# Softmax of every attention group by query class instead of by batch row, with moved waits and another end, in an eight-core transformer block

### Which function is being tuned?

```python
K = 2.0 * jnp.einsum('chn,hnl->chl', C, jnp.exp(dtA[:, :, None] * ell)).real     # h, 16 x 192 x 512
...
qkv = jnp.einsum('bsh,ph->bsp', layernorm(h), weight_qkv).reshape(b, s, 4, 6 * 128)  # 4 groups: 4 q heads, k, v
scores = jnp.einsum('bsgqd,btgd->bgqst', q, k) / sqrt(128)
attn = softmax(where(causal, scores, min))
h = h + jnp.einsum('bse,he->bsh', einsum('bgqst,btgd->bsgqd', attn, v), weight_proj)
...
scores = softmax(layernorm(h) @ router_weight.T + router_bias)
topk_w, topk_idx = jax.lax.top_k(scores, 8)
h = h + flat * topk_w.sum(-1, keepdims=True) + jnp.einsum('tk,tkh->th', topk_w, expert_bias[topk_idx])  # flat = layernorm(h)
```

### Which lines change?

Scores, maxima, exponentials, reciprocals and normalising of a group go by class of queries: the first 128 queries of both rows (part 0), then the rest of both (part 1), with steps that are each half as large or less. The semaphore `probs` counts three steps in a group in place of two. In `turn_probs` the output products stand ahead of the wait for the second row. Other waits and pieces of work move: the second gram of the weights goes behind the last `ssm`; `store_sub` and `high_weights` are reordered on ScalarE; `low_weights(0)` is done in one piece ahead of the tokens; `values(2)` goes ahead of `bound(2)`; the output factor and the centring of the router weights go from group 0 to group 1; in the end the second tile's share is worked out on VectorE, GpSimd scales its tokens, and one operation of VectorE combines them.

```diff
@@ -98,7 +98,7 @@
     out = [("XX", 0), ("XX", 1)] + [("A0", j) for j in range(QPG + 1)]
     out += [("V", 0), ("XX", 2), ("V", 1)] + [("R0", j) for j in range(QPG + 1)]
     for g in range(NKV):
-        out += [("S", g, b, r) for b in range(2) for r in range(2)]
+        out += [("S", g, b, r) for r in range(2) for b in range(2)]
         if g < NKV - 1:
             out += [("A", g + 1, j) for j in range(QPG + 1)]
         out += [("T", g, i) for i in range(4)]
@@ -375,6 +375,12 @@
         SPLIT_BEFORE = {1: (0, 1), 2: (2, 3), 3: (6, 7)}
         ACT_SQUARES_AFTER = {("R0", 1): (0,), ("R0", QPG): (2,), ("A", 1, 2): (4,), ("A", 1, 3): (6,)}
         DVE_SQUARES_AFTER = {("A", 1, 2): (5,), ("A", 1, 3): (7,)}
+
+        PARTS = (slice(0, QPG), slice(QPG, 6))
+
+        def softmax_step(g, part, b2):
+
+            return 4 * g + 2 * part + b2 + 1
 
         def store_products(queue, n):
             k, m = divmod(n, SUBS)
@@ -557,8 +563,9 @@
                         mm = split_product(b[:, h * S0:(h + 1) * S0], 1, lambda t, l: qT[:, l, b2, h * S0:(h + 1) * S0],
                                            lambda t, r: kT[:, r, b2, 0:S0])
                     mm.then_inc(full, 1)
-                    if g == 0 and b2 == 0:
-                        ready(("R0", QPG))
+                if g == 0:
+                    ready(("R0", QPG))
+                for b2 in range(2):
                     b = take(("S", g, b2, 1))
                     for r2 in range(2):
                         at = QPG * S0 + r2 * P
@@ -568,14 +575,15 @@
 
             def turn_probs(g, between=()):
                 for b2 in range(2):
-                    pe.wait_ge(probs, 2 * g + b2 + 1)
                     if b2 == 1:
                         for j, heads in between:
                             output_group(g - 1, j, heads)
+                    pe.wait_ge(probs, 3 * g + b2 + 1)
                     b = take(("T", g, b2))
                     for h in range(QPG):
                         mm = pe.transpose(b[:, h * P:(h + 1) * P], P0[:, b2, h, :], ident)
                     mm.then_inc(full, 1)
+                pe.wait_ge(probs, 3 * g + 3)
                 b = take(("T", g, 2))
                 for b2 in range(2):
                     for r2 in range(2):
@@ -646,15 +654,14 @@
             pe.wait_ge(re_made, 1)
             bound(0)
             for n in range(NSUB):
-                if n == NSUB - 1:
-                    for c in (2, 3):
-                        pe.wait_ge(w_in[c], 16)
-                    pe.wait_ge(sin_made, NSUB)
-                    gram(gram_bank[1], row_blocks(row_end(1), row_end(NKV - 1))).then_inc(gram_full, 1)
                 ssm(n, range(BLK // 2))
                 if n + 3 < NSUB:
                     wrapped_phases(n + 3)
                 ssm(n, range(BLK // 2, BLK))
+            for c in (2, 3):
+                pe.wait_ge(w_in[c], 16)
+            pe.wait_ge(sin_made, NSUB)
+            gram(gram_bank[1], row_blocks(row_end(1), row_end(NKV - 1))).then_inc(gram_full, 1)
             xx(0)
             xx(1)
             pe.wait_ge(r_in, 48)
@@ -689,8 +696,8 @@
                         output_group(g - 1, TT - 1, range(QPG // 2))
                 turn_probs(g, [(TT - 1, range(QPG // 2, QPG))] if g == NKV - 1 else ())
                 if g == 0:
+                    values(2)
                     bound(2)
-                    values(2)
                 for t in range(BATCH):
                     attend(g, t)
                 if 0 < g < NKV - 1:
@@ -855,19 +862,20 @@
             square_second_rows()
             sine_values(3)
             store_sub(0)
-            high_weights(0)
             sine_values(4)
             store_sub(1)
+            store_sub(2)
             sine_values(5)
-            store_sub(2)
             store_sub(3)
-            for n in range(1, 5):
+            for n in range(3):
                 high_weights(n)
             store_sub(4)
+            high_weights(3)
+            high_weights(4)
             act.preload_act_table(ACT.Exp)
+            store_sub(5)
             for task in TASKS[0:2]:
                 high_part(task)
-            store_sub(5)
 
             def high_parts(tasks_):
                 for task in tasks_:
@@ -884,9 +892,9 @@
 
             high_parts(TASKS[2:INDEX[("S", 0, 0, 0)]])
             for g in range(NKV):
-                for b2 in range(2):
-                    act.wait_ge(neg_max, 2 * g + b2 + 1)
-                    for i in range(6):
+                for part, b2 in ((0, 0), (0, 1), (1, 0), (1, 1)):
+                    act.wait_ge(neg_max, softmax_step(g, part, b2))
+                    for i in range(PARTS[part].start, PARTS[part].stop):
                         t = P0[:, b2, i, :] if i < QPG else P1[:, i - QPG, b2, :]
                         e = act.activation(t, t, ACT.Exp, bias=nmx[:, b2, i:i + 1], scale=alpha[:, min(g, 1):min(g, 1) + 1],
                                            accum_out=sums[:, b2, i:i + 1])
@@ -913,13 +921,6 @@
                 act.wait_ge(eb_full, 1)
                 act.wait_ge(inverted, 1)
                 act.activation(z[:, 0, :], acc[0][:, :], ACT.Copy, scale=small[:, 3, 0:1]).then_inc(scaled, 1)
-
-            def scale_second_experts():
-
-                act.wait_ge(eb_full, 2)
-                act.wait_ge(second_share, 1)
-                act.activation(acc[1][:, :], acc[1][:, :], ACT.Identity, scale=small[:, 3, 1:2],
-                               bias=small[:, 7, 1:2]).then_inc(scaled, 1)
 
             copy_h(0)
             copy_h(1)
@@ -931,7 +932,6 @@
             copy_weights(1)
             router_exps(2)
             copy_weights(2)
-            scale_second_experts()
             store_last(act, 1)
 
         @block.gpsimd
@@ -968,11 +968,15 @@
 
             def normalise(g):
                 for b2 in range(2):
-                    pool.wait_ge(recips, 2 * g + b2 + 1)
-                    pool.tensor_tensor(P0[:, b2], P0[:, b2], rec[:, b2, 0:QPG].unsqueeze(2).broadcast_to([P, QPG, S0]), ALU.mult)
+                    pool.wait_ge(recips, softmax_step(g, 0, b2))
+                    pool.tensor_tensor(P0[:, b2], P0[:, b2], rec[:, b2, 0:QPG].unsqueeze(2).broadcast_to([P, QPG, S0]),
+                                       ALU.mult).then_inc(probs, 1)
+                for b2 in range(2):
+                    pool.wait_ge(recips, softmax_step(g, 1, b2))
                     r1 = rec[:, b2, QPG:6].unsqueeze(2)
                     pool.tensor_tensor(P1[:, :, b2, 0:S0], P1[:, :, b2, 0:S0], r1.broadcast_to([P, 2, S0]), ALU.mult)
-                    pool.tensor_tensor(P2[:, :, b2], P1[:, :, b2, S0:SEQ], r1.broadcast_to([P, 2, S1]), ALU.mult).then_inc(probs, 1)
+                    last = pool.tensor_tensor(P2[:, :, b2], P1[:, :, b2, S0:SEQ], r1.broadcast_to([P, 2, S1]), ALU.mult)
+                last.then_inc(probs, 1)
 
 
             a_im, b_re, b_im = (par[:, i, :] for i in (A_IM, B_RE, B_IM))
@@ -1008,26 +1012,27 @@
             for j in range(BATCH):
                 root(1, f_var, f_rstd, j)
 
-            def share_of(j):
-
-                s = [small[:, i, j:j + 1] for i in range(8)]
-                pool.wait_ge(picked, j + 1)
-                pool.wait_ge(inverted, j + 1)
+            def share_of_first():
+
+                s = [small[:, i, 0:1] for i in range(8)]
+                pool.wait_ge(picked, 1)
+                pool.wait_ge(inverted, 1)
                 own(pool.tensor_tensor(s[5], s[4], s[3], ALU.mult))
-                own(pool.tensor_tensor(s[5], s[5], rstd[:, 1, 1, j:j + 1], ALU.mult))
+                own(pool.tensor_tensor(s[5], s[5], rstd[:, 1, 1, 0:1], ALU.mult))
                 pool.tensor_scalar(s[6], s[5], 1.0, None, ALU.add, ALU.bypass)
-                return pool.tensor_scalar(s[7], mv[:, 1, j, 0:1], s[5], -1.0, ALU.mult, ALU.mult)
+                return pool.tensor_scalar(s[7], mv[:, 1, 0, 0:1], s[5], -1.0, ALU.mult, ALU.mult)
 
             def scale_and_shift(j):
 
                 return pool.tensor_scalar(h2[:, j, :], h2[:, j, :], small[:, 6, j:j + 1], small[:, 7, j:j + 1], ALU.mult, ALU.add)
 
-            own(share_of(0))
+            own(share_of_first())
             root(1, f_var, f_rstd, TT - 1)
             own(scale_and_shift(0))
-            share_of(1).then_inc(second_share, 1)
             pool.wait_ge(scaled, 1)
             pool.tensor_tensor(z[:, 0, :], z[:, 0, :], h2[:, 0, :], ALU.add).then_inc(first_made, 1)
+            pool.wait_ge(second_share, 1)
+            scale_and_shift(1).then_inc(second_added, 1)
             pool.wait_ge(last_share, 1)
             scale_and_shift(TT - 1).then_inc(last_added, 1)
 
@@ -1142,8 +1147,8 @@
             def centre(which, dst, src, j, done):
                 dve.tensor_scalar(dst, src, mv[:, which, j, 0:1], rstd[:, which, 1, j:j + 1], ALU.subtract, ALU.mult).then_inc(done, 1)
 
-            def mask_max(g, b2):
-                for r2 in range(2):
+            def mask_max(g, r2):
+                for b2 in range(2):
```

(82 more changed lines are left out.)

### Where does the old version spend its time?

How to read it: one execution, slowest core, us unless ns; L and a number is a source line. 1 busy time by engine, 2 the same in 40 slices (tenths; PEclk the granted TensorE clock), 3 DMA queues, 4 the chain that set the end, 5 groups by cost and what they waited for, 6 DMA issues and landing times.

```text
span 175.9 us, 3666 instructions; the slowest of 8 cores (174.7 to 175.9 us)
## 1 busy us (share of the span) xinstructions
PE 150.3 (85%) x1358; PEld 99.1 (56%) x1358; DVE 135.6 (77%) x389; ACT 114.6 (65%) x261; POOL 55.4 (31%) x76
## 2 busy tenths in 40 slices
PE   0066959975999979999899999999999997899991
PEld 0013747765988639666456656476546753545750
DVE  2999999999589883999989896677656492357763
ACT  3089796997943248799598982489916497421460
POOL 2540298999130010068000190001700007101381
PEclk9999999998799999999999999999999999999996
DMA  5999993134422059920000000000000000000005
GB/s 86 297 281 332 332 317 115 34 63 91 72 44 56 17 207 264 380 108 0 0 4 0 0 0 4 0 2 2 4 0 0 0 4 0 0 0 0 4 0 179
DMA packets 9569, 14.50 MB, mean 82 GB/s; under 512 B 6928, under 2 KB 7440, under 8 KB 8528
## 3 DMA queue, kind: packets, MB, share of 16 engines
q1 hardware_dynamic: 9296, 14.01, 26.8%
q10 hardware_dynamic: 256, 0.26, 0.5%
HBM read 12.70 MB, written 1.57 MB: 81 GB/s over the span
## 4 chain that ended last, share of the span: by engine, by line
PE 43%; DVE 23%; ACT 15%; DMA 8%; POOL 4%; issue 4%; SPq 0%; DVEq 0%; ACTq 0%; POOLq 0%
PE four L624 14%; PE four L543 11%; PE four L524 5%; DMA H<-ssm_out 5%; ACT P L891 3%; ACT S L785 3%; DVE P L1155 2%; DVE oT L1113 2%; DMA ssm_out<-S 2%; PE four L596 2%; ACT w_arena L797 2%; PE four L711 2%; DVE qT L1134 2%; ACT cosine L773 1%; ACT cosine L771 1%
## 5 line engine op out<-in xcount | busy, mean ns | idle before, releaser
L543 PE MATMUL four<-xT,w_arena 128*128 128x384 f16 (+2 forms) x300 | 40.1, 294 | 0.3 <-DVE xT L1134 0.3
L543 PEld LDWEIGHTS four<-xT,w_arena 128*128 128x128 f16 x300 | 26.8, 98 | 12.7 <-DVE xT L1134 0.6
L624 PE MATMUL four<-wp_arena,oT 128*128 128x512 f16 x144 | 32.6, 379 | 1.5 <-POOL P L975 1.5
L972 POOL TENSOR_TENSOR P<-P,rec 128x512 f32<-128x512 f32 x8 | 9.2, 1150 | 68.0 <-DVE rec L1163 68.0
L891 ACT ACTIVATE P<-P,nmx,alpha 128x128 f32<-128x128 f32 (+1 forms) x48 | 23.8, 499 | 1.0 <-DVE nmx L1159 0.8
L624 PEld LDWEIGHTS four<-wp_arena,oT 128*128 128x128 f16 x144 | 13.9, 98 | 17.3 <-POOL P L975 1.7
L463 PE MATMUL four<-cosine,cp_re 64*64 64x64 f32 x192 | 14.9, 257 | 3.8 <-POOL cp_im L962 3.8
L463 PEld LDWEIGHTS four<-cosine,cp_re 64*64 64x64 f32 x192 | 13.3, 160 | 5.5 <-issue 3.2
L1119 DVE SCALAR_TENSOR_TENSOR w_arena<-w_arena,w_scale 128x1024 f16<-128x1024 f32 (+2 forms) x12 | 16.0, 1344 | 0.4 <-ACT w_arena L797 0.4
L1134 DVE SCALAR_TENSOR_TENSOR PT<-four,PT 128x512 f16<-128x512 f32 (+1 forms) x16 | 9.0, 617 | 8.9 <-ACT PT L827 8.9
L827 ACT ACTIVATE PT<-four 128x512 f16<-128x512 f32 (+1 forms) x16 | 7.6, 546 | 12.1 <-PE four L577 12.1
(11 more groups left out here) (179 smaller groups left out, 302.2 us busy)
## 6 DMA issues: line engine op xcount, KB each, us to landing
wp_arena<-in_wp SPq DMA_DIRECT2D x4, 1024.0 KB, 11.3
w_arena<-in_wq SPq DMA_DIRECT2D x3, 1280.0 KB, 21.1
w_arena<-in_wq SPq DMA_DIRECT2D x1, 2304.0 KB, 14.1
ssm_out<-S SPq DMA_DIRECT2D x10, 64.0 KB, 1.8
H<-ssm_out SPq DMA_DIRECT2D x4, 128.0 KB, 3.4
out<-z SPq DMA_DIRECT2D x2, 256.0 KB, 2.1
tab<-in_phase_constants SPq DMA_DIRECT2D x1, 384.0 KB, 6.5
par<-in_par SPq DMA_DIRECT2D x1, 336.0 KB, 5.0
```

The source lines that it names most:

```text
L543: mm = pe.matmul(b[:, 0:cols.stop - cols.start], w_parts[:, row, l, k, :], xT[:, r, k, cols], start=(l + r + k == 0), stop=(l == 1 and k = ...
L624: mm = pe.matmul(acc[j][:, :], oT[:, l, h, j * P:(j + 1) * P], wp[:, g * QPG + h, r, :], start=(g == 0 and h == 0 and c == 0), stop=(g == ...
```

### What were the times without the change?

| what | value |
|---|---|
| median of 3 runs | 178.61 us (177.88 to 180.29) |
| profiled execution | 178.06 us, span of the slowest core 175.9 us |
| spans of the eight cores | 174.7 to 175.9 us |
| busy share PE / DVE / ACT / POOL | 85% / 77% / 65% / 31% |
| chain that ended last, by engine | PE 43%, DVE 23%, ACT 15%, DMA 8% |
| TensorE busy, 93 to 139 us of the span | 46.00 of 46.00 us |
| TensorE busy, 139 to 155 us | 14.18 of 16.00 us |

### What happened to the run time?

The edit saved 0.93% of the run time.

The changed kernel takes 177.66 us (median of 19 runs, 176.79 to 178.20); the kernel before, timed beside it, 179.76 us (177.88 to 182.42). The ratio is 0.9907 (95% interval 0.9881 to 0.9934): 0.93% faster, about 1.7 us. The medians lie 2.1 us apart; the ratio leaves out executions in which the cores of one die ran slower at a lower clock. The profiled execution took 178.20 us, against 178.06 us for the profiled one before. That is the longest of the changed kernel's times and one of the shortest of the kernel before, so the two profiles serve to compare stages, and the gain is read from all 19 executions of either.

The account below looks back on a forecast made before the run. TensorE was taken to set the pace, with only its short idle gaps to be won. The terms -0.5 - 0.5 - 1.6 + 0.2 = -2.4 us led from about 178.4 us to 176.0 us, range 174.3 to 177.9 us.

Parts of the forecast that it names:

- group 3: Projections to second row's probabilities: TensorE's 1.51 us stand nearly all comes back, with 0.2 us before the first transposes; -1.6 us.
- group 0: VectorE's lateness makes TensorE wait 0.69 us for nrm; values(2) ahead of bound(2) hides part of it; net -0.5 us.
- The failed step: In group 0, VectorE's added scalings and reciprocals cost 0.8 us; moving out output factor and router centring gives about that back.
- The third token tile's wait: Before its transposes on TensorE: the 0.90 us gap should close, the gram makes first transposes 0.4 us later; net -0.5 us.
- The end: VectorE takes the second tile's share, GpSimd scales two tiles in a row; last combination starts perhaps later, +0.2 us.

### Why the prediction came near in group 3 and was wrong about group 0 and the first part

The measured gain is 0.93%, about 1.7 us. Its main cause is the new order of the softmax in group 3, which takes the first 128 queries of both batch rows first (the first class) and then the rest of both (the second class). The time from the projections of group 3, which run within group 2, to the new tokens fell from 43.28 to 41.43 us, by 1.85 us, on every core. Group 0 gave back 0.35 us (20.73 to 21.08 us) and the end 0.12 us (15.50 to 15.62 us). Outside the spans about 0.36 us fell away (2.13 to 1.77 us, medians), of which the class order alone brought 0.3 us; its cause stays open. These four come to -1.7 us, the measured gain, an estimate from rows of several runs; so the first part, up to the attention, brought about nothing in sum. The prediction said -2.4 us, from 178.4 to 176.0 us; the kernel before took 179.76 us beside the changed one. That its total is no farther off is in part luck: a gain outside the spans that it had not in its sum makes up for part of what group 0 and the first part did not bring.

**Group 3, near in size; of its two causes one is enough.** It was forecast at -1.6 us and brought -1.85 us. The prediction named two causes and did not part them: the output products now stand ahead of the wait for the second row, and that row's first class is normalised sooner. Moved alone in the kernel before, the products shortened the stage by 1.25 us. But the class order alone, with the products behind the wait, shortened it by the whole 1.85 us; and in the changed kernel, putting the products back behind the wait changed no stage by more than 0.02 us. GpSimd's rows show why, on the slowest core before and after:

```profile
149.71 0.40 POOL L975 TENSOR_TENSOR P<-P,rec 128x128 f32<-128x128 f32 x1
```

```profile
147.45 2.99 POOL L972 TENSOR_TENSOR P<-P,rec 128x512 f32<-128x512 f32 x2 [18.02 <-DVE rec L1169]
```

Before, TensorE's wait ended with the last operation of the second row, at 150.11 us, 32.9 us after the start of group 3's projections (117.22 us). Now it needs only that row's first class, done at 150.44 us, 31.0 us after that start (119.41 us), and the wait is over by the time that TensorE arrives; what is then not to be waited for can't be saved again.

**Group 0, wrong in sign.** It was forecast at -0.5 us and cost 0.35 us. The failed step set the added steps on VectorE (four scalings of the maxima and four reciprocals in place of two each, 0.8 us) against the work moved out of the group, as if they met at the same point. They don't: TensorE's next need is the bank that VectorE frees with the last low parts of the keys. Start of group 1's projections and that row, before (core 4) and after (core 1):

```profile
71.49 9.91 PE L543 MATMUL four<-xT,w_arena 128*128 128x384 f16 x60
...
82.97 0.62 DVE L1134 SCALAR_TENSOR_TENSOR kT<-four,kT 128x256 f16<-128x256 f32 x2
```

```profile
71.78 9.91 PE L549 MATMUL four<-xT,w_arena 128*128 128x384 f16 x60
...
84.37 0.62 DVE L1139 SCALAR_TENSOR_TENSOR kT<-four,kT 128x256 f16<-128x256 f32 x2
```

The row started 11.48 us after the projections before and 12.59 us after, 1.11 us later; the added steps and a stop of 0.22 us between them make 0.86 us of that, and the rest is that VectorE began the group's maxima 0.25 us later against the projections. The moved work (output factor and router centring, 0.72 us before) stood behind that point. The class order alone cost 1.03 us in this group; the other moves of the change bring 0.68 us of it back.

A second wait was not seen at all, but it costs nothing of its own. GpSimd multiplied the first class of both rows in two operations back to back, 3.91 us for the two, while VectorE squared weights, and TensorE stood 0.75 us for the rest of the probabilities. It then stood 0.88 us for the keys, and without the first wait it would have stood there the longer. On two cores on which TensorE came later (its granted clock had been 0.81 from 63 to 78 us) there was no wait for GpSimd, and it still stood 0.66 and 0.87 us for the keys. The time of such a GpSimd operation depends on its neighbour: in the eleven profiles, on all cores, one of 128x512 took 1.9 to 2.0 us where VectorE's squares or low parts of the output weights ran beside it for over 0.6 us, and 1.04 us everywhere else. The Trainium skill says on its page "GPSIMD Engine Reference", section "1. Specifications", that GpSimd's memory interfaces are shared with VectorE, with contention where VectorE's instruction has two inputs in SBUF; these operations of VectorE have two, and the trace agrees. No run took the squares away, so this share is argued from the durations.

**The third token tile's wait, read off one core.** Forecast at -0.5 us: 0.90 us of idle time closed, less 0.4 us for the gram. The first half failed because the 0.90 us was there on the slowest core alone; core 4 of the same profile had its transposes right behind the products ahead of them, and so had the other six:

```profile
62.16 0.66 PE L532 MATMUL four<-cst,xn 128*128 128x128 f32 x4
```

In its place, cores that kept their clock got from the first state-space product to group 1 in 46.32 to 46.36 us after the change and in 46.2 to 47.7 us (median 46.6 us) before, about 0.3 us less, and the others took 47.6 to 48.7 us, up to 2 us more. And the early eviction of the last product cost more than it brought on most cores that kept their clock: with ScalarE's old order put back whole the third tile did not wait on seven of eight cores either (1.09 us on the eighth), and three of the five cores that kept their clock reached group 1 in 45.65 to 45.82 us (the others in 46.30 and 47.29 us). The rows put this down to the eviction (1.20 us), which no longer stood ahead of the first two tiles' evictions; that run moved other pieces of ScalarE's work too, and the eviction was not moved alone.

**The clock and the slowest core, not in the forecast at all.** The gram is a product of the weights with themselves and needs no coefficients, so ahead of the last state-space product it fills the time in which that product's coefficients are made. Behind it, TensorE stands there, and the gram then sits between that product and the first transposes. Stretches of the slowest core before and after (length, busy us of PE, PEld, DVE, ACT, POOL, PE clock, DMA share, GB/s):

```profile
44.00:46.00 2.00, 2.00 (x31) 1.88 (x28) 1.27 (x2) 2.00 (x3) 0.69 (x1) 0.50 0.74 121
46.00:48.00 2.00, 2.00 (x35) 1.90 (x34) 0.76 (x2) 1.93 (x4) 0.00 (x0) 0.96 0.10 18
```

```profile
44.00:46.00 2.00, 1.40 (x29) 1.21 (x25) 1.97 (x4) 1.10 (x3) 1.99 (x2) 0.52 0.49 108
46.00:48.00 2.00, 0.46 (x9) 0.49 (x11) 1.86 (x3) 1.97 (x4) 0.67 (x1) 0.50 0.11 27
48.00:50.00 2.00, 2.00 (x43) 2.00 (x42) 0.59 (x1) 1.95 (x3) 0.00 (x0) 0.50 0.55 98
```

The clock falls near 42 to 44 us on about half the cores with either order (0.50 is the lower of the two levels, 1.2 GHz). With the gram ahead it was down for 3.4 us each time (25 of 48 cores, six profiles), and on none of 48 cores was it at 0.53 or less in 48 to 50 us. With the gram behind it was down for 6.8 us on 9 of 40 cores, or fell at 47 us, on 3; these are the 12 of 40 with 0.53 or less in 48 to 50 us (five profiles). TensorE had waited up to 3.0 us for the coefficients before it on such cores, but on seven of the twelve only 0.6 to 0.9 us, and on four cores of the changed kernel 1.5 us with no loss of clock, so the length of that wait alone doesn't decide it. The cost is in the rows: on the core of 176.4 us four of the last products' matmuls took 0.48 us, and 0.33 us where the clock was whole; the first transposes were 51.7 to 53.4 us into the span on the changed kernel's four cores with the low clock and 50.1 to 50.5 us on the others. "TensorE: Matmul & The Clock Gate" in the Trainium skill, section "What's actually happening", has the throttled state as the default that activity releases; the trace agrees that the drops to 0.5 come in the part where TensorE keeps waiting, and never in groups 1 to 3 of these profiles. With the gram ahead a late loss is rarer but not absent: 4 of 48 cores lost their clock at 50.9 to 51.8 us, and had spans of 174.9 to 176.8 us. This is why the undisturbed cores of the profile gained (174.7 and 175.0 us before on two cores with no fall near 42 us, 173.7 to 173.9 us after) while the slowest did not (175.9 and 176.4 us). What the gram's place is worth in the metric is not shown: with the gram ahead again the kernel took 178.13 us, ratio 0.9868 (0.9819 to 0.9918) to the kernel before beside it, and the interval overlaps that of the changed kernel. Why the clock falls on one core and not on the next was not settled.

**A second way to a slow core.** With the third eviction ahead of the last sine values, 9 of 48 cores had VectorE wait 1.6 to 2.0 us for these; with the old order none of 40. It costs time without the low clock in 48 to 50 us, too: with the gram ahead again, the four cores with this wait took 48.1 to 48.3 us from the first product to group 1, the four without it 46.3 to 46.9 us. With the gram behind, all five cores with this wait had the low clock in 48 to 50 us, but seven had it without. The expectation that this wait happens only on cores with a low clock until 36 us, and that it causes the later loss of clock, was refuted.

**The end, slightly oversized.** Forecast at +0.2 us, it measured +0.12 us.

### What carries over to other kernels?

Two changes that remove the same wait don't add: before crediting either, work out the wait that the other leaves. A step added to a saturated engine costs at the next point where another engine needs its result, and work taken off it behind that point doesn't pay for it. Where the slowest of eight cores is the metric, read a wait on several cores before counting on it, and when filler work is taken out of a stretch in which TensorE waits, look at the clock of every core.

### What did the runs show of the hardware?

Cores of one execution, with one program, differed by up to 3.8 us (172.9 to 176.7 us, with the gram ahead). 3.1 us of that arose between the first state-space product and group 1 (46.33 and 49.41 us), where the slow core had the lower of TensorE's two clock levels for 6.8 us. Such falls came at different places on different cores. On one chip the granted clock also fell to 0.81, for 15 us at a time on up to four cores of an execution.

Two float32 operations of GpSimd over 128x512 with a broadcast factor took 3.91 us beside VectorE's squares of weights, and one took 1.04 us without them. Of the four squares over 128x1024 the second, beside GpSimd's second operation, took 1.84 us and the others 1.19 to 1.33 us, though the first ran beside GpSimd too.

The device time was longer than the longest span by 2.1 us for the kernel before and by 1.8 us for every kernel with the class order; the cause is open.
